# The tower's layer-norm squares moved from ScalarE to GpSimd, with a new merged order

### What does this kernel compute?

```python
def layernorm(x, w, b):
    mu = jnp.mean(x, axis=-1, keepdims=True)
    var = jnp.mean(jnp.square(x - mu), axis=-1, keepdims=True)
    return (x - mu) * jax.lax.rsqrt(var + EPS) * w + b
...
h = jnp.concatenate([cls, tok], axis=1) + pos_embed          # (64, 197, 128)
for i in range(DEPTH):                                        # DEPTH = 4
    y = layernorm(h, ln1_w[i], ln1_b[i])
    qkv = (y @ qkv_w[i] + qkv_b[i]).reshape(B, NTOK, 3, HEADS, hd)
    qkv = qkv.transpose(2, 0, 3, 1, 4)
    q, k, v = (qkv[0], qkv[1], qkv[2])
    attn = jax.nn.softmax(jnp.einsum('bhnd,bhmd->bhnm', q, k) * scale, axis=-1)
    o = jnp.einsum('bhnm,bhmd->bhnd', attn, v)
    o = o.transpose(0, 2, 1, 3).reshape(B, NTOK, DIM)
    h = h + (o @ proj_w[i] + proj_b[i])
    y = layernorm(h, ln2_w[i], ln2_b[i])
    y = jax.nn.gelu(y @ fc1_w[i] + fc1_b[i], approximate=False)
    h = h + (y @ fc2_w[i] + fc2_b[i])
return layernorm(h, norm_w, norm_b)
...
h = _L0_tok_ref(x, ...)
h = jnp.concatenate([jnp.broadcast_to(cls_tok, (h.shape[0], 1, h.shape[2])), h], axis=1)
h = h + _L0_attn_ref(_layernorm(h, axis=-1), ...)             # retention
h = h + _L0_ffn_ref(_layernorm(h, axis=-1), ...)              # 8 experts, hidden 512
h = h + _L1_attn_ref(_layernorm(h, axis=-1), ...)             # linear attention
h = h + _L1_ffn_ref(_layernorm(h, axis=-1), ...)              # 8 experts, hidden 256
```

### Which lines change?

In the tower (`ln_h`), the square of each image's 198 columns is a `tensor_tensor` multiplication of `h` with itself on GpSimd in place of an activation on ScalarE. The other squares (`ln_z`, `moe0_out`) and the one in `center_read` stay on ScalarE. The square still waits for the same signals. `TIMES`, `HANDOVER` and the three constants of the merge have new values, so that the order of the instructions of both groups on all engines is another one; the operations themselves are otherwise the same. Most entries of `TIMES` are left out below.

```diff
@@ -96,53 +96,53 @@
 
 
 TIMES = {
...
-    "ln_h": {"rstd": (0.734, 0.664, -2158.2), "scale": (0.36, 0.271, -3039.9), "square": (0.36, 0.258,
-        2316.9), "stat": (0.5, 0.43, 9999)},
...
+    "ln_h": {"rstd": (0.751, 0.665, -4938.6), "scale": (0.361, 0.277, -3081.6), "square": (0.4, 0.38, -44.4),
+        "stat": (0.602, 0.43, 8960.9)},
...
+    "ln_z": {"rstd": (1.082, 0.994, -895.3), "scale": (0.567, 0.507, -6305.2), "square": (0.524, 0.423,
+        4775.6), "stat": (0.829, 0.665, -6596.9)},
...
 
 def normalized_by_image(add, after):
 
-    sq = [add("act", "square", b, after[b]) for b in range(NB)]
+    sq = [add("pool", "square", b, after[b]) for b in range(NB)]
     st = [add("pe", "stat", b, sq[b]) for b in range(NB)]
     r = [add("act", "rstd", b, st[b]) for b in range(NB)]
     return [add("dve", "scale", b, r[b]) for b in range(NB)]
@@ -375,11 +375,11 @@
 
 HANDOVER = {("act", "pe"): 0.1, ("dve", "pe"): 0.1, ("act", "dve"): 0.035, ("dve", "act"): 0.035, ("pe", "act"):
             0.038, ("pe", "dve"): 0.039, ("act", "act"): 0, ("dve", "dve"): 0, ("pe", "pe"): -0.2,
-            ("act", "pool"): 0.12, ("pool", "dve"): 0.12}
-
-YIELD = 0.085
-AHEAD = -69
-LOAD_COUNTS = 0.145
+            ("act", "pool"): 0.12, ("pool", "dve"): 0.12, ("dve", "pool"): 0.12, ("pool", "pe"): 0.2}
+
+YIELD = 0.083
+AHEAD = -70.3
+LOAD_COUNTS = 0.093
 TABLE_LOAD = 1.28
 ENGINES = ('pe', 'act', 'dve', 'pool')
 
@@ -1019,14 +1019,12 @@
 
                                 act.preload_act_table_set("natural_log_exp_and_others")
                         if op == "square":
-                            cols = image(i) if kind == "ln_h" else ALL
-                            act.wait_ge(S["h"], at["h"] - (NB - 1 - i if kind == "ln_h" else 0))
                             wait(act, S["stat_psum"], at["stat_psum"])
                             if kind == "ln_z":
                                 act.wait_ge(S["z"], at["z"])
                             if kind == "moe0_out":
                                 act.wait_ge(S["s"], at["s"] + 1)
-                            act.activation(G.sq[:, cols], (G.h if kind == "ln_h" else G.z)[:, cols], ACT.Square).then_inc(S["sq"], 1)
+                            act.activation(G.sq, G.z[:, :], ACT.Square).then_inc(S["sq"], 1)
                         elif op == "center_read":
                             act.wait_ge(S["cen_psum"], at["cen_psum"] + 1)
                             act.activation(G.u, bank(G, 1), ACT.Copy).then_inc(S["cen"], 1)
@@ -1352,6 +1350,11 @@
                             pool.wait_ge(S["conv_psum"], at["conv_psum"] + NB)
                             pads = G.keys[:, 0:8 * NC].bitcast(F32).rearrange("p (k n) -> p k n", n=TOK)[:, :, 0:1]
                             pool.memset(pads, 0.0).then_inc(S["zeroed"], 1)
+                        elif op == "square" and engine == "pool":
+                            pool.wait_ge(S["h"], at["h"] - (NB - 1 - i))
+                            wait(pool, S["stat_psum"], at["stat_psum"])
+                            pool.tensor_tensor(G.sq[:, image(i)], G.h[:, image(i)], G.h[:, image(i)], ALU.mult)\
+                                .then_inc(S["sq"], 1)
                         elif op == "k_fix":
 
                             grp, par = divmod(i, 2)
```

More of the change, by code:

```diff
@@ L98 @@
 TIMES = {
[L99 to L109, removed]
@@ L110 @@
-    "ln_full": {"center": (0.828, 0.665, 316.8), "center_read": (0.891, 0.776, -8113.2), "rstd": (1.081, 0.993,
-        6297.2), "scale": (0.566, 0.484, -3663.7), "stat": (0.828, 0.665, 15331.5)},
-    "ln_h": {"rstd": (0.734, 0.664, -2158.2), "scale": (0.36, 0.271, -3039.9), "square": (0.36, 0.258,
-        2316.9), "stat": (0.5, 0.43, 9999)},
-    "ln_z": {"rstd": (1.081, 0.994, -3076.6), "scale": (0.556, 0.474, -3751.8), "square": (0.522, 0.423,
-        6242), "stat": (0.828, 0.665, -5934.8)},
@@ L116 @@
[L116 to L138, removed]
@@ L139 @@
-    "tower_out": {"tower_out": (0.682, 0.622, 6866.4)},
+    "attn": {"av": (0.88, 0.81, 4915.4), "exp": (0.497, 0.381, 2041), "o_sum": (0.373, 0.271, -4906.1),
+        "o_read": (0.336, 0.216, -5809.9), "o_scale": (0.366, 0.281, -7603.9), "proj": (0.573, 0.428,
+        -7137.5), "proj_add": (0.415, 0.331, -6242.5), "rsum": (0.771, 0.696, 9008.9), "st": (0.611,
+        0.541, -9793.8)},
+    "conv": {"conv": (2.817, 2.654, 4418.7), "conv_h": (0.363, 0.303, -813.6)},
+    "linear": {"av": (0.88, 0.81, 6004.9), "decay": (1.046, 0.964, -13178.5), "floor": (0.57, 0.479, -9810.2),
+        "k_scale": (0.571, 0.487, -6156.1), "norm": (0.831, 0.667, 9720.9), "o_read": (0.501, 0.401,
+        -2910.2), "proj": (0.853, 0.689, -8449.2), "proj_add": (0.56, 0.5, -2741.4), "q_scale": (0.554,
+        0.477, -5182.1), "qk": (0.829, 0.665, -6042), "qk_square": (0.501, 0.381, -5838.5), "rnorm":
+        (1.19, 1.098, 3522.7), "st": (0.711, 0.457, 3149), "v": (1.037, 0.873, -8819.2), "v_read":
+        (0.597, 0.497, 16221.1)},
@@ new lines @@
+    "ln_full": {"center": (0.921, 0.721, -2131.8), "center_read": (0.892, 0.778, -8149.7), "rstd": (1.082,
+        0.994, 6946.3), "scale": (0.567, 0.484, -6409.6), "stat": (0.829, 0.665, 18103.1)},
+    "ln_h": {"rstd": (0.751, 0.665, -4938.6), "scale": (0.361, 0.277, -3081.6), "square": (0.4, 0.38, -44.4),
+        "stat": (0.602, 0.43, 8960.9)},
+    "ln_z": {"rstd": (1.082, 0.994, -895.3), "scale": (0.567, 0.507, -6305.2), "square": (0.524, 0.423,
+        4775.6), "stat": (0.829, 0.665, -6596.9)},
@@ new lines @@
+    "mlp": {"fc1": (0.5, 0.403, -283.5), "fc2": (0.5, 0.338, -3569.5), "fc2_add": (0.42, 0.339, -14346.4),
+        "gelu": (0.584, 0.489, 8407.3)},
+    "moe": {"acc": (0.571, 0.482, 2805.2), "ct_read": (0.501, 0.381, -10143.6), "down": (0.828, 0.665,
+        -14058.1), "gap_exp": (0.206, 0.112, 4214.1), "gate": (0.865, 0.72, -6501.1), "gateT": (0.342,
+        0.179, -3794.2), "gates": (2.553, 2.476, 13489.8), "hid_relu": (0.591, 0.473, -6257.9),
+        "hid_tanh": (0.591, 0.489, -12085.4), "spread": (0.331, 0.168, 4989.8), "spread_read": (0.501,
+        0.381, 2117.7), "term": (0.629, 0.538, 2100.5), "top": (1.352, 1.266, 526.5), "up": (0.829,
+        0.665, -8779.8)},
@@ new lines @@
+    "moe0_out": {"affine": (0.706, 0.608, -385.4), "out_add": (0.572, 0.512, 45), "rstd": (1.082, 1.112, 6395.7),
+        "scale": (0.566, 0.506, 2049.7), "square": (0.532, 0.439, 3416.9), "stat": (0.933, 0.769, 3081),
+        "sum_z": (0.552, 0.468, -8622.6)},
+    "moe1_out": {"out_add": (0.57, 0.51, -6201.3), "out_read": (0.597, 0.497, -12624.6), "out_turn": (0.642,
+        0.478, 8704.4)},
+    "qkv": {"k_low": (0.627, 0.552, -9181.7), "k_read": (0.678, 0.564, -7710.2), "max": (0.969, 0.886,
+        -14183.3), "max_parts": (0.57, 0.401, -12644.3), "max_rows": (0.527, 0.364, -6246), "q_mask":
+        (0.671, 0.566, 510.5), "q_shift": (0.62, 0.537, -9606.6), "q_both": (0.629, 0.547, -9497), "qk":
+        (0.829, 0.665, -6545), "smax": (0.427, 0.355, 4031.6), "k_fix": (0.679, 0.659, -3456.7), "v":
+        (1.037, 0.966, 5193), "v_read": (0.627, 0.477, -2009)},
@@ new lines @@
+    "retention": {"av": (1.509, 1.346, -10699.1), "exp": (0.742, 0.632, -8007), "max": (0.56, 0.478, -5046),
+        "max_parts": (0.38, 0.32, 5281.9), "o_scale": (1.175, 1.092, 4503.8), "probsum": (1.506, 1.344,
+        2462.3), "q_read": (0.492, 0.381, 2478.2), "q_round": (0.367, 0.307, -9328.5), "qk": (0.829,
+        0.758, -8749.6), "rsum": (1.018, 0.918, -4523.2), "smax": (0.51, 0.349, -3851.2), "st": (1.419,
+        1.295, -60.8), "v": (1.037, 0.873, 1088.5), "v_read": (0.597, 0.494, 4622.2)},
@@ L140 @@
+    "tower_out": {"tower_out": (0.684, 0.624, 11181)},
 }
 def normalized_by_image(add, after):
-    sq = [add("act", "square", b, after[b]) for b in range(NB)]
+    sq = [add("pool", "square", b, after[b]) for b in range(NB)]
     st = [add("pe", "stat", b, sq[b]) for b in range(NB)]
```

### What does the profiler show before the change?

One profiled execution on the slowest core, in us unless ns is written; L12 is line 12 of the kernel. 1 busy time (PEld: TensorE's weight loads), 2 busy tenths in 40 slices (PEclk: granted clock), 3 DMA queues, 4 the chain that ended last, 5 costly groups with the idle time before them and its releaser, 6 DMA issues. The chain is left out here.

```text
span 7081.2 us, 115480 instructions
## 1 busy us (share of the span) xinstructions
PE 6207.9 (88%) x41828; PEld 3953.1 (56%) x41828; DVE 3665.8 (52%) x8793; ACT 4989.3 (70%) x10490; POOL 549.2 (8%) x624
## 2 busy tenths in 40 slices
PE   3898898988989898898888989889889898988989
PEld 3555555555555555555555555555555555565554
DVE  2636546364563645546355463654636456364563
ACT  0776868677686776868758687685876768677686
POOL 1001000010100101001010010100101010010100
PEclk9999999999999999999989999999999999999999
DMA  4002020110202002020010200202011020100202
GB/s 95 1 6 24 1 29 1 14 17 1 29 1 28 2 1 30 1 28 3 9 22 1 28 3 4 27 1 29 1 14 17 1 29 1 23 8 1 30 1 29
DMA packets 115684, 105.10 MB, mean 15 GB/s; under 512 B 8004, under 2 KB 113616, under 8 KB 114480
## 3 DMA queue, kind: packets, MB, share of 16 engines
q1 hardware_dynamic: 102096, 91.13, 10.3%
q10 hardware_dynamic: 13024, 6.49, 0.4%
HBM read 91.10 MB, written 6.49 MB: 14 GB/s over the span
## 5 line engine op out<-in xcount | busy, mean ns | idle before, releaser
L1121 ACT ACTIVATE workB<-psB,vec 128x396 f32<-128x396 f32 x768 | 448.4, 590 | 322.0 <-PE psB L973 316.3
L1121 ACT ACTIVATE workA<-psA,vec 128x396 f32<-128x396 f32 x768 | 447.9, 591 | 315.0 <-PE psA L973 306.4
L996 PE MATMUL psA<-workA,w 128*128 128x396 f32 x1536 | 647.4, 507 | 0.0
L996 PE MATMUL psB<-workB,w 128*128 128x396 f32 x1536 | 638.1, 499 | 0.0
L1071 ACT ACTIVATE workB<-psB 99x396 f32<-99x396 f32 x1024 | 458.0, 505 | 76.5 <-PE psB L855 66.7
L1194 DVE TENSOR_REDUCE negmB<-psB 99x4 f32<-99x788 f32 x512 | 490.7, 970 | 34.4 <-PE psB L830 33.8
L1194 DVE TENSOR_REDUCE negmA<-psA 99x4 f32<-99x788 f32 x512 | 488.3, 970 | 4.4 <-PE psA L830 2.5
L1071 ACT ACTIVATE workA<-psA 99x396 f32<-99x396 f32 x1024 | 457.1, 503 | 42.8 <-PE psA L855 42.2
L973 PE MATMUL psA<-workA,w 128*128 128x396 f32 x1024 | 430.8, 504 | 31.2 <-ACT workA L1121 30.7
L973 PE MATMUL psB<-workB,w 128*128 128x396 f32 x1024 | 431.4, 505 | 26.5 <-ACT workB L1121 15.5
L996 PEld LDWEIGHTS psB<-workB,w 128*128 128x128 f32 x1536 | 286.8, 190 | 208.8 <-issue 16.3
(11 more groups left out here) (377 smaller groups left out, 13429.1 us busy)
## 6 DMA issues: line engine op xcount, KB each, us to landing
arenaA<-in_x SPq DMA_DIRECT2D x204, 189.0 KB, 9.4
arenaB<-in_x SPq DMA_DIRECT2D x204, 189.0 KB, 10.1
w<-in_m_w SPq DMA_DIRECT2D x2, 2048.0 KB
out<-workB ACTq DMA_DIRECT2D x16, 198.0 KB
out<-workA ACTq DMA_DIRECT2D x16, 198.0 KB
w<-in_m_w SPq DMA_DIRECT2D x2, 1024.0 KB
wqk<-in_w_qk SPq DMA_DIRECT2D x1, 1024.0 KB
fc<-in_w_fc SPq DMA_DIRECT2D x2, 512.0 KB
```

The lines of the kernel that those rows point to most:

```text
L996: pe.matmul(bank(G, 2 + e % 2), w2[n][:, i, :], G.hid[:, i % 4, :], start=(f == 0), stop=(f == ft - 1)).then_inc(S["down"], 1)
L1121: act.activation(G.hid[:, i % 4, :], bank(G, r % 2), ACT.Gelu_apprx_tanh if n == 0 else ACT.Relu, bias=v("m0_b1" if n == 0 else "m1_b1", i ...
```

### How fast was the old version?

| | before |
|---|---|
| median of 3 runs | 7079.87 us (7073.02 to 7093.62) |
| profiled execution's own time | 7082.89 us |
| span in its profile | 7081.2 us |
| mean granted TensorE clock | 0.986 |
| TensorE matmuls busy | 6207.9 us, 88% |
| ScalarE busy | 4989.3 us, 70% |
| VectorE busy | 3665.8 us, 52% |
| GpSimd busy | 549.2 us, 8% |

### Faster or slower?

New time over old: 1.0364, so slower.

The changed kernel takes 7345.24 us (median of 4 runs, 7331.07 to 7349.2) against 7076.44 us (median of 4 runs): a ratio of 1.0364 on record, 95% interval 1.035 to 1.0379. It is slower by 3.6%, where 7048 us and a small gain were forecast. The kernel before was measured again beside the experiments, at 7088.0 and 7082.9 us; the loss is 269 us against 7076.4 and 257 us against 7088.0.

What follows compares the result with a forecast made beforehand. Neither TensorE (85%) nor ScalarE (81%) was taken as saturated; static queues and hand-overs set the pace. From 7079.9 us, minus 72 plus 48 gave about 7056, minus 8 gave 7048 us, range 6985 to 7120.

Steps and rivals of the forecast that it cites:

- The relief of ScalarE: Tower: 576 small squares leave ScalarE, freeing at least 144 us of queue time, about half counting: minus 72 us.
- The square on GpSimd: Tower: a 198-column square on GpSimd takes 0.34 to 0.68 us, taken as 0.5 us.
- Each norm 0.5 us later: Tower's 288 norms: second statistic about 0.5 us later, two thirds filled by the other group: plus 48 us.
- The image copies: GpSimd's queue: copies of about 3 us each can sit ahead of a square, once a round; no separate term.
- The rebuilt order: Instruction order: placing other work behind the squares regains some of the delay, put at 8 us.
- The strongest way to the slower side: Tower norms: pass 0.68 us or more, each norm costs 0.9 us, half exposed: 130 against 72 us, near 7135 us.

### Why was the prediction wrong?

The main cause of the measured outcome is the queue of GpSimd: once a round, group B's first two squares stood behind the zeroing of the pads and behind group A's column copies, which themselves waited for a DMA. With the copies alone put behind those squares the kernel took 7213.6 us in place of 7345.2, and with the zeroing behind them too 7177.8 us: 167 us of a loss of 257 to 269 us (the kernel before took 7088.0 us beside these runs and 7076.4 us in the first comparison). The second cause is the new order itself. With the squares left on ScalarE it took 7222.1 us against 7088.0, 134 us more. With the squares on GpSimd and the queue freed, the old order took 7121.8 us and the new one 7177.8, so there the order is worth 56 us. The move of the squares as such, with the queue freed, cost 39 us in the old order (7082.9 to 7121.8 us) and saved 44 us in the new one (7222.1 to 7177.8 us), which had been merged for squares on GpSimd. The parts depend on each other: the order costs 56 or 134 us according to where the squares are.

Point by point:

- **The relief of ScalarE, put at minus 72 us, half of a freed 144 us.** The freed time was right: with the squares moved in the old order, ScalarE's busy time fell from 4989.3 us to 4839.9. What it is worth was measured only together with the cost of the squares on GpSimd, for which the forecast had minus 72 plus 48, minus 24 us. That sum was minus 44 us in the new order and plus 39 us in the old one, so the sign hung on the order, and a busy share of 81% could not give the half. In the old order with the queue freed, a 140 us stretch of the tower showed TensorE busy for 118.27 us where it had been 118.31, while ScalarE went from 113.9 to 107.2: there the relief became idle time.
- **The square on GpSimd, put at 0.5 us.** Right: 517 ns, two in a row 0.99 us.
- **Each norm 0.5 us later, plus 48 us.** Over-sized. In the old order with the queue freed, the time from the second image's h to its z, over the eight later norms of a round, rose from 26.1 to 26.6 us in group B and from 25.0 to 25.5 us in group A, about 0.06 us a norm and some 14 us in all. In the changed kernel TensorE's idle time for A's squares rose by only 3 us, from 33.4 to 36.4. Part of the reason is that on GpSimd the second square can run beside the first rsqrt, where ScalarE ran one behind the other; how much of the delay this hides was not measured.
- **The image copies, "about 3 us each, can sit ahead of a square as well, but come once a round".** This is the step that failed worst: it was seen and then given no price. The two copies take 5.6 us, they first wait for their DMA, and the one norm behind them went from 2.69 to 10.95 us on the average of the 16 rounds: 8.3 us x 16 = 132 us. It stopped both groups, as TensorE's queue had B's statistic at its head (6.61 us idle) and ScalarE's had B's rsqrt (12.34 us idle), with A's experts behind both. With the copies put behind the squares this norm took 4.42 us and the kernel 131.7 us less. The row for it was in the trace of before: A's copies began at 1445.72 us, 3 us behind B's first square at 1442.76. The zeroing of the pads, which waits for the convolutions of both images, was not among the things that could sit ahead of a square; it was worth another 36 us.
- **The clock.** It was left out of the sum. The clock withheld, counted as time at the full clock, is (1 - 0.986) x 7081 = 99 us before and (1 - 0.964) x 7347 = 264 us after; with the queue freed in the new order it is (1 - 0.979) x 7170 = 151 us. In the stall shown, TensorE was busy 3.39 of 10 us, and its clock was at 1.2 GHz before it went on. The Trainium skill ("TensorE: Matmul & The Clock Gate", section "Part 1: The HAM clock gate") describes a gate that activity opens; the trace agrees, as the clock falls to 1.2 GHz at each of the 14 long stalls of B's first norm, and at this place in no round of the kernel before. These microseconds overlap with the others and are not added to them.
- **The rebuilt order, put at minus 8 us.** Wrong in sign, and the second step that failed: plus 134 us with the squares on ScalarE, plus 56 us with them on GpSimd and the queue freed. A new merge had been taken for an adjusted one. 20.5 us of ScalarE are 16 more table loads; the tower of group A grew from 210.3 to 218.0 us a round and that of B from 224.9 to 230.6 us.

The strongest way to the slower side had been a slow square with half of each norm exposed, 7135 us. The time came out on that side, by other causes: the pass took 0.52 us, and the delay of each norm stayed small. What makes the new order's tower slower beyond the table loads is open. Open too is what the 39 us are made of that the squares on GpSimd cost in the old order with the queue freed, beyond the 14 us of the later norms. Two candidates are in the trace, neither of them tested: VectorE's 32 passes that are stretched beside copies (below) last 41.6 us longer than undisturbed ones before and 62.7 us longer in this kernel, and `k_fix`, of which B's four in a round's first layer begin 0.1 to 0.3 us later behind their ScalarE reads than before.

### What carries over to other kernels?

When an operation is moved to an idle engine, read that engine's queue and not its busy share: list what stands ahead of the new operation, what each of those waits for, and whether a DMA is among it. Put bulk copies that wait for a load behind the short operations that others wait for, and price a stall with the whole machine behind it, clock included. Keep the order fixed when an operation is moved, and change the order as a step of its own: here each cost about 135 us alone. Then measure the two together as well: with GpSimd's queue freed, the same move cost 39 us in one order and saved 44 us in the other.

### What did the runs show of the hardware?

A VectorE pass with two operands in SBUF stretches while GpSimd copies. In the old order with the queue freed:

```profile
1448.08 2.87 POOL L542 COPY arenaA<-arenaA 96x1568 f32<-96x1568 f32 x1
...
1448.53 2.85 DVE L1307 TENSOR_TENSOR q_bfA<-q_bfA,workA 128x396 f32<-128x396 f32 x1
```

The line's own view in the kernel before shows the same pass, ns as least/median/most:

```profile
L1307 DVE TENSOR_TENSOR q_bfB<-q_bfB,workB x224: 570/571/3253, 429.6 to 7050.4; 128x396 f32<-128x396 f32 x112
```

A pass of 571 ns takes up to 3253 ns, more than five times as long, and all 32 of its passes that were stretched in the kernel before ran beside a copy. The Trainium skill ("GPSIMD Engine Reference", section "8. Key points") says that GpSimd shares its SBUF interfaces with VectorE, with contention for VectorE instructions that have two SBUF inputs; these rows agree. The short squares do it too. A small VectorE pass with both operands in SBUF, in the kernel before and after (ns as least/median/most):

```profile
L1207 DVE TENSOR_TENSOR mtB<-negmB,mtB x80: 176/298/302, 180.7 to 6866.0; 99x32 bf16<-99x32 f32 x64, 99x4 bf16<-99x4 f32 x16
...
L1205 DVE TENSOR_TENSOR mtB<-negmB,mtB x80: 177/299/576, 179.4 to 7129.8; 99x32 bf16<-99x32 f32 x64, 99x4 bf16<-99x4 f32 x16
```

In the changed kernel 30 passes of this kind, of both groups, took 569 to 577 ns in place of 299, each beside a square of 517 ns on GpSimd. VectorE's passes over `z`, which read one operand from PSUM, kept their 0.36 us, beside copies as well.
